# Attention kernel on eight cores: reciprocal norms spread by two DMAs through DRAM in place of eight PE transposes

## The chip, the cores and the metric

The kernel runs on the 8 cores of one Trainium2 chip. The metric is the device time of one execution in microseconds (us), taken from the slowest core. Each core has five engines that run their own instruction streams in order and meet only at semaphores: PE (TensorE, the matrix engine), DVE (VectorE), ACT (ScalarE), POOL (GpSimd) and SP (SyncE, which here only issues DMAs). SBUF is the on-chip memory of 128 partitions, PSUM the banks into which PE writes its results, DRAM the memory outside.

## The reference

The reference passes x (32 batches of 128 x 1024, float32) through four residual layers. The change concerns the first one alone, a linear attention over the context, followed by a normalisation of each column:

```python
qh = softmax(Wq @ q, axis=-2) * SCALE          # over the 64 values of a head, 8 heads
kh = softmax(Wk @ k, axis=-1)                  # over the 1024 positions
context = einsum('bhdn,bhen->bhde', kh, vh)    # per head 64 x 64
out = einsum('bhde,bhdn->bhen', context, qh)
out = Wo @ out + bo                            # 128 x 1024 for each batch
norm = maximum(sqrt(sum(out * out, axis=1)), 1e-12)   # one number for each of 1024 columns
x1 = x + out / norm * g * sqrt(128)
```

Here q is the layer norm of x over its last axis, and k = v = the context. The three later layers (a routed feed-forward, a grouped attention and a sign feed-forward) follow on x1. The change does not touch them.

## The kernel before

Each core runs the first layer for all 32 batches and keeps the row statistics of every x1 (`keep`); only the first four batches (`OWN`), the core's own, store their x1, and the later layers work on those. The first layer is the function `layer0_attention`. The tile that a batch works on is 128 partitions (the channels) by 1024 columns, in two halves of 512 columns.

The work of a batch is cut into some 50 pieces, each a small function that issues one or a few instructions. A table `AT` gives each piece a time in ticks at which it is due for batch 0; a batch is 32 ticks long (`BATCH`), and `EVERY` says which pieces come more often (every 4 ticks for each of eight column tiles, every 8 for each of four pairs). Every engine walks through the ticks, and at each tick its list in `issue(...)` fixes the order of the pieces that fall together. So the table and the lists together write out one fixed order of instructions for each engine, in which pieces of three or four batches are interleaved. Ticks are no times: at run time an engine goes on as soon as the semaphores that the next instruction waits for are there (`done(engine, semaphore, n)` waits until piece n has signalled).

Products are made exact enough by splitting each factor into a high and a low part and taking three matmuls (`product`, L89 to L91). The pieces, by engine:

- Keys: PE `make_k0..3` into `k_bank`, DVE `max_k` (L727), ACT `exp_k` (L646), DVE `turn_k` (32x32 transposes, L733), SP `shuffle_k` (16 small DMAs between SBUF tiles, L433), PE `add_to_c` (L563). DVE `invert_k` (L757, L759) takes the reciprocal of the key sums and scales it.
- Queries, once for each pair of column tiles: PE `make_q`, DVE `less_max` (L738, L741), ACT `exp_q` (L651), DVE `invert_sum` (sum L747, reciprocal `q_inv` L751), POOL `norm_q` (L488, waits for `q_inv`), PE `turn_q` (transposes, L571), ACT `copy_q` (L660, L661), POOL `low_q` (L496).
- Layer norm of x: DVE `row_stats` (L719 to L722), POOL `row_scale`, ACT `make_xn`, POOL `low_xn` (L482).
- Output: PE `mix_heads` (L582, writes `o_bank[0]`), ACT `scale_mix`, POOL `low_mix` (L501), PE `make_out0` into `o_bank[1]` and `make_out1` into `o_bank[0]`, ACT `take_out` (squares into the SBUF tile `sq`, L689, and the output with its bias into `o_sb`, traced as `a_o`).
- Norms, the part that is changed: PE `sum_squares` (L601: eight matmuls that turn `sq` into 8 columns of `o_bank[1]`, one norm square for each position, laid over partitions), DVE `floor_norm` (L764: `n_max`, the maximum with 1e-24), POOL `inverse_norm` (L506: `n_inv`, the power -0.5 of 128 x 8 numbers), PE `spread_norms0` and `spread_norms1` (L609: four transposes each, of a column of `n_inv` broadcast to 128 x 128, so that every partition gets the 512 reciprocals of a half, in `o_bank[0]` and `o_bank[1]`), DVE `scale_out0` and `scale_out1` (L769: `o` times `g` times that bank), POOL `add_x` (L511), DVE `see_x1` (L774 to L777).

The output banks thus serve one after the other as place of the mixed heads, of the output, of the norm squares and of the spread norms; `mix_heads` of the next batch waits for `scale_out0` of this one, and its `make_out0` for `scale_out1`. The tile `sq` is dead from `sum_squares` on until `take_out0` of the next batch.

SP issues, for each batch, `load_x`, `load_ctx`, `store_x1` (the first four batches), `shuffle_k` and `load_ctxT`; each waits on SP for its semaphores, and what stands behind it in SP's order waits with it.

Of the kernel before, what the change touches and what calls it, by code (L numbers as in the profile page):

```python
# [23 lines left out]
P = 128  # L24
# [3 lines left out]
DM = 1024  # L28
# [65 lines left out]
def make_identity(nc, eng, ident, made):  # L94
# [10 lines left out]
EVERY = {"norm_q": PAIR, "low_q": TILE, "turn_q": TILE, "add_to_c": TILE, "make_q": PAIR, "copy_q": TILE, "exp_q": PAIR, "invert_sum": PAIR, "less_max": PAIR}  # L105
# [3 lines left out]
    "load_x": -38, "store_x1": 79, "load_ctxT": -44, "load_ctx": -98, "shuffle_k": -14,  # L109
    "row_scale": -22, "norm_q": 4, "add_x": 76, "inverse_norm": 56, "low_q": 14, "low_xn": -17, "low_ctx": -66,  # L110
    "low_mix": 35,
    "make_out1": 50, "make_out0": 43, "turn_q": 13, "mix_heads": 34, "make_k3": -35, "add_to_c": 3, "make_k1": -50,
    "spread_norms1": 67, "spread_norms0": 63, "make_k0": -57, "make_k2": -44, "make_q": -7, "sum_squares": 55,
    "take_out0": 45, "exp_k1": -47, "high_ctx": -71, "scale_mix": 37, "take_out1": 51, "copy_q": 13, "exp_q": 0,
# [174 lines left out]
def layer0_attention(nc, sems, x_in, ctx_in, ctxT_in, opening, keep, x1_dram):  # L289
# [6 lines left out]
    with ExitStack() as ctx:  # L296
# [19 lines left out]
        def psum(name, width=HALF):  # L316
# [66 lines left out]
            sem(n) for n in ("out_made", "o_taken", "n_ready", "n_floored", "n_powed", "n_spread", "o_scaled", "x1_made"))  # L383
        block = ctx.enter_context(nc.Block())
# [26 lines left out]
        def _(sp):  # L411
# [40 lines left out]
        def _(pool):  # L452
# [60 lines left out]
            def step(u):  # L513
                issue(u, ("row_scale", row_scale), ("norm_q", norm_q), ("add_x", add_x),
                      ("inverse_norm", inverse_norm), ("low_q", low_q), ("low_xn", low_xn), ("low_ctx", low_ctx),
                      ("low_mix", low_mix))
# [4 lines left out]
        def _(pe):  # L521
# [52 lines left out]
            def mix_heads(i):  # L574
# [4 lines left out]
                done(pe, o_scaled, 2 * (i - 1))  # L579
# [24 lines left out]
            def spread_norms(i, half):  # L604

                done(pe, n_powed, i)
                for t in range(KT // 2):
                    at = half * (KT // 2) + t
                    mm = nc.tensor.transpose(o_bank[half][:, t * P:(t + 1) * P], n_inv[:, at:at + 1].to_broadcast([P, P]),  # L609
                                             ident[:, :])  # L610
                mm.then_inc(n_spread, 1)

            def step(u):
                issue(u, ("make_out1", make_out, 1), ("make_out0", make_out, 0), ("turn_q", turn_q),
                      ("mix_heads", mix_heads), ("make_k3", make_k, 3), ("add_to_c", add_to_c),
                      ("make_k1", make_k, 1), ("spread_norms1", spread_norms, 1),
                      ("spread_norms0", spread_norms, 0), ("make_k0", make_k, 0), ("make_k2", make_k, 2),
                      ("make_q", make_q_pair), ("sum_squares", sum_squares))
# [4 lines left out]
        def _(act):  # L623
# [76 lines left out]
            def step(u):  # L700
                issue(u, ("take_out0", take_out, 0), ("exp_k1", exp_k, 1), ("high_ctx", high_ctx),
                      ("scale_mix", scale_mix), ("take_out1", take_out, 1), ("copy_q", copy_q), ("exp_q", exp_q),
                      ("make_xn", make_xn), ("copy_c", copy_c), ("exp_k0", exp_k, 0), ("exp_k3", exp_k, 3),
                      ("exp_k2", exp_k, 2))
# [4 lines left out]
        def _(dve):  # L709
# [69 lines left out]
            def step(u):  # L779
                issue(u, ("max_k2", max_k, 2), ("max_k3", max_k, 3), ("row_stats", row_stats),  # L780
                      ("invert_k", invert_k), ("see_x1", see_x1), ("scale_out0", scale_out, 0),
# [1235 lines left out]
```

## Time and profile before

| | |
|---|---|
| time, median of 3 runs (lowest to highest) | 1421.62 us (1418.71 to 1608.69) |
| the profiled execution's own time | 1419.56 us |
| its span on the slowest core (core 1) | 1417.6 us |
| spans of the eight cores | 1405.9 to 1417.6 us |
| mean granted TensorE clock, by core | 0.953 to 0.961 of full speed |
| PE busy | 1288.5 us (91%), 6442 matmuls |
| DVE busy | 1140.3 us (80%), 1581 instructions |
| POOL busy | 986.3 us (70%), 771 instructions |
| ACT busy | 942.5 us (66%), 1569 instructions |
| first floor of the norms to the last | 135.0 to 1072.8 us, 32 of them |

The profile is of one execution, on the slowest of the eight cores, and its times count from the start of the span. Busy times are sums of an engine's instructions without overlap. In a timeline a row gives start, duration, engine, line of the kernel, operation, output and inputs with their shapes, and in brackets how long the engine stood idle before it and which instruction it had waited for. The first layer takes about three quarters of the span; before it weights are loaded, and behind it come the three later layers for the core's own batches.

### The profile page before, as it was taken

To read this page: it belongs to the slowest core of one execution; us is meant where nothing else is said; L and a number is where in the kernel's file an instruction comes from. 1 tells how busy PE (TensorE), PEld (TensorE's weight loads), DVE (VectorE), ACT (ScalarE), POOL (GpSimd) and SP (SyncE) were. 2 spreads that over 40 slices of the span, in tenths; PEclk is the share of its full clock that TensorE was granted. 3 is DMA by queue.
4 is the path that set the end of the run, shared out by engine and by line. 5 is a ranking of instruction groups with operands and counts; after the bars stand their busy time and mean duration, and the time that the engine had idled before them with its cause. 6 is when DMAs were issued, how large, how long until landed. Compare 5 with 4: busy or idle time off the path is not lost. (4 is left out here: it accounts for less than half of the span.)

```text
span 1417.6 us, 19445 instructions; the slowest of 8 cores (1405.9 to 1417.6 us)
## 1 busy us (share of the span) xinstructions
PE 1288.5 (91%) x6442; PEld 962.1 (68%) x6442; DVE 1140.3 (80%) x1581; ACT 942.5 (66%) x1569; POOL 986.3 (70%) x771
## 2 busy tenths in 40 slices
PE   7479999999999999999999999999993688983898
PEld 6257777777777777777777777777762466661686
DVE  3388999999999999999999999999863578984612
ACT  3357877878787887788787878878762446554410
POOL 0148999999999999999999999999893223222200
PEclk9789999999999999999999999999995599996899
DMA  8265554655454455454446545444502300155020
GB/s 259 78 148 120 154 129 120 134 130 123 107 146 105 105 126 129 117 118 135 105 108 131 128 111 134 119 105 101 120 19 82 119 30 16 38 172 193 0 74 30
DMA packets 170055, 156.57 MB, mean 110 GB/s; under 512 B 12130, under 2 KB 150180, under 8 KB 168676
## 3 DMA queue, kind: packets, MB, share of 16 engines
q1 hardware_dynamic: 169956, 155.33, 43.1%
q8 instruction: 52, 0.85, 0.2%
q14 instruction: 47, 0.39, 0.1%
HBM read 78.74 MB, written 9.44 MB: 62 GB/s over the span
## 5 line engine op out<-in xcount | busy, mean ns | idle before, releaser
L496 POOL TENSOR_TENSOR a_q_T_lo<-a_q_T_raw,a_q_T_hi 128x512 fp32r<-128x512 f32 x256 | 328.1, 1282 | 18.1 <-ACT a_q_T_raw L661 18.1
L563 PE MATMUL a_qT_and_c<-a_k_expT,a_ctxT 128*128 128x512 f32 x512 | 265.3, 600 | 0.7 <-DMA a_k_expT<-a_k_blocks 0.7
L488 POOL TENSOR_TENSOR a_q_sm<-a_q_sm,a_q_inv 128x1024 f32<-128x1024 f32 x128 | 243.8, 1905 | 7.2 <-DVE a_q_inv L751 7.1
L660 ACT CAST a_q_T_hi<-a_qT_and_c 128x512 fp32r<-128x512 f32 x256 | 150.4, 587 | 85.2 <-PE a_qT_and_c L571 82.4
L571 PEld LDWEIGHTS a_qT_and_c<-a_ident,a_q_sm 128*128 128x128 f32 x1024 | 125.6, 143 | 69.1 <-issue 61.2
L727 DVE TENSOR_REDUCE a_k_neg<-a_k_bank 128x1 f32<-128x1024 f32 x126 | 152.4, 1209 | 21.2 <-PE a_k_bank L91 21.2
L747 DVE TENSOR_REDUCE a_q_sum<-a_q_sm 128x16 f32<-128x1024 f32 x128 | 153.2, 1197 | 9.8 <-ACT a_q_sm L651 9.8
L741 DVE TENSOR_TENSOR a_q_sm<-a_q_wide,a_q_neg 128x1024 f32<-128x1024 f32 x128 | 156.7, 1225 | 4.5
L571 PE MATMUL a_qT_and_c<-a_ident,a_q_sm 128*128 128x128 f32 x1024 | 155.3, 274 | 3.9 <-ACT a_q_T_raw L661 3.9
L733 DVE STREAM_TRANSPOSE a_k_blocks<-a_k_exp 128x1024 f32<-128x1024 f32 x128 | 156.5, 1224 | 0.6 <-ACT a_k_exp L646 0.3
L646 ACT ACTIVATE a_k_exp<-a_k_bank,a_k_neg 128x1024 f32<-128x1024 f32 x126 | 142.3, 1130 | 16.1 <-DVE a_k_neg L727 16.0
L661 ACT COPY a_q_T_raw<-a_qT_and_c 128x512 f32<-128x512 f32 x256 | 152.9, 597 | 0.0
L738 DVE TENSOR_REDUCE a_q_neg<-a_q_wide 128x16 f32<-128x1024 f32 x128 | 148.7, 1162 | 1.6 <-PE a_q_wide L91 1.6
L89 PE MATMUL a_k_bank<-a_ctx_hi,a_wkT_hi 128*128 128x512 f32 x252 | 130.3, 517 | 16.7 <-ACT a_k_exp L646 11.9
L651 ACT ACTIVATE a_q_sm<-a_q_sm 128x1024 f32<-128x1024 f32 x128 | 137.2, 1072 | 8.8 <-DVE a_q_sm L741 8.8
L89 PE MATMUL a_q_wide<-a_wqT_hi,a_xn_hl_hi 128*128 128x512 f32 x256 | 111.8, 437 | 2.4 <-DVE a_q_sm L741 2.4
L563 PEld LDWEIGHTS a_qT_and_c<-a_k_expT,a_ctxT 128*128 128x128 f32 x512 | 89.1, 190 | 19.8 <-issue 6.9
L91 PE MATMUL a_q_wide<-a_wqT_hi,a_xn_hl_lo 128*128 128x512 f32 x256 | 101.7, 397 | 0.0
L91 PE MATMUL a_o_bank<-a_q_T_hi,a_mix_hl_lo 128*128 128x512 f32 x256 | 101.6, 397 | 0.0
L689 ACT ACTIVATE a_sq<-a_o_bank,a_bo 128x512 f32<-128x512 f32 x64 | 44.2, 690 | 86.0 <-PE a_o_bank L91 86.0
L90 PE MATMUL a_q_wide<-a_wqT_lo,a_xn_hl_hi 128*128 128x512 f32 x256 | 101.3, 396 | 0.0
L90 PE MATMUL a_o_bank<-a_q_T_lo,a_mix_hl_hi 128*128 128x512 f32 x256 | 101.1, 395 | 0.0
(267 smaller groups left out, 2961.2 us busy)
## 6 DMA issues: line engine op xcount, KB each, us to landing
a_k_expT<-a_k_blocks SPq DMA_DIRECT2D x512, 128.0 KB, 2.9
a_ctx_raw<-in_ctx_dram SPq DMA_DIRECT2D x32, 512.0 KB, 6.5
a_x<-in_x_dram SPq DMA_DIRECT2D x32, 512.0 KB, 5.7
a_ctxT<-in_ctx_T_dram SPq DMA_DIRECT2D x32, 512.0 KB, 4.7
b_wq_raw<-in_L_xattn_Wq_dram SPq DMA_DIRECT2D x8, 512.0 KB, 10.9
wo_raw<-in_L_xattn_Wo_dram SPq DMA_DIRECT2D x4, 1024.0 KB, 10.9
sign_raw<-in_L_ffn_sign_dram SPq DMA_DIRECT2D x4, 1024.0 KB, 19.7
kv_ctxT<-in_ctx_T_dram SPq DMA_DIRECT2D x8, 256.0 KB, 5.6
```

What stands on the lines that cost most here:

```text
L89: nc.tensor.matmul(out, lhs[0], rhs[0], start=first, stop=False)
L90: nc.tensor.matmul(out, lhs[0], rhs[1], start=False, stop=False)
L91: return nc.tensor.matmul(out, lhs[1], rhs[0], start=False, stop=last)
L488: nc.gpsimd.tensor_tensor(sm, sm, q_inv[n % 2][:, :].unsqueeze(2).to_broadcast([P, 2 * H0, D0]), ALU.mult).then_inc(q_normed, 1)
L496: nc.gpsimd.tensor_tensor(lo, raw, hi.bitcast(F32), ALU.subtract).then_inc(q_low, 1)
L563: nc.tensor.matmul(c_bank[:, :], ctxT[i % 2][:, m], k_expT[i % 2][:, m], start=(m == 0), stop=(m == KT - 1)).then_inc(c_step, 1)
L571: mm = nc.tensor.transpose(qT_bank[:, t * P:(t + 1) * P], q_sm[s // 2 % NPAIR][:, at:at + P], ident[:, :])
L661: nc.scalar.copy(raw, qT_bank[:, :]).then_inc(q_stored, 1)
L727: nc.vector.tensor_reduce(k_neg[:, t:t + 1], key_bank(i, t)[:, :], AX.X, ALU.max, negate=True).then_inc(k_maxed, 1)
L733: nc.vector.transpose(k_blocks[i % 2][:, :, t], k_exp[t % NKE][:, :].rearrange("p (b n) -> p b n", n=QUAD)).then_inc(k_turned, 1)
L741: nc.vector.tensor_tensor(q_sm[n % NPAIR][:, :].rearrange("p (h d) -> p h d", d=D0), qv, q_neg[n % 2][:, :].unsqueeze(2).to_broadcast([P, ...
L747: nc.vector.tensor_reduce(q_sum[n % 2][:, :], q_sm[n % NPAIR][:, :].rearrange("p (h d) -> p h d", d=D0), AX.X, ALU.add).then_inc(q_summed, 1)
```

## The change

The eight transposes of `spread_norms` go. In their place SP writes `n_inv` to a DRAM scratch of 2 x 1024 words (`store_norm`: 128 x 8 words, each partition's eight words 512 bytes apart) and, when that has landed, reads the row of 1024 words back into all 128 partitions of the dead tile `sq` (`spread_norms`, 512 KB into SBUF). `scale_out` takes its last factor from `sq` instead of from `o_bank`, and both halves wait for the same DMA. With that some waits change: `inverse_norm` waits until the last batch's store has read `n_inv`; `mix_heads` waits for the last batch's `take_out1` instead of its `scale_out0`, `make_out0` for its `floor_norm` instead of its `scale_out1`, and `take_out0` waits for its `scale_out1`, since `sq` is now read there. The table `AT` and all the lists of `issue` are new as well, so that the order of nearly every engine moves.

```diff
 AT = {
-    "load_x": -38, "store_x1": 79, "load_ctxT": -44, "load_ctx": -98, "shuffle_k": -14,
...
+    "shuffle_k": -18, "load_x": -39, "load_ctxT": -14, "spread_norms": 68, "store_x1": 84, "load_ctx": -96,
...
+        norm_stored = sem("norm_stored")
...
+            def store_norm(i):
+                done(sp, n_powed, i)
+                sp.dma_start(norm_dram[i % 2].rearrange("(t p) -> p t", p=P), n_inv[:, :],
+                             allow_slow_non_contiguous=True).then_inc(norm_stored, 16)
+
+            def spread_norms(i):
+
+                sp.wait_ge(norm_stored, 16 * (i + 1))
+                sp.dma_start(sq[:, :], norm_dram[i % 2].partition_broadcast(P)).then_inc(n_spread, 16)
...
             def inverse_norm(i):
                 done(pool, n_floored, i)
-                done(pool, n_spread, 2 * i - 1)
+                if i >= 1:
+                    pool.wait_ge(norm_stored, 16 * i)
...
             def mix_heads(i):
...
                 done(pe, c_copied, i)
-                done(pe, o_scaled, 2 * (i - 1))
+                done(pe, o_taken, 2 * (i - 1) + 1)
...
                 if half == 0:
                     done(pe, mix_split, i)
-                    done(pe, o_scaled, 2 * (i - 1) + 1)
+                    done(pe, n_floored, i - 1)
...
-            def spread_norms(i, half):
-
-                done(pe, n_powed, i)
-                for t in range(KT // 2):
-                    at = half * (KT // 2) + t
-                    mm = nc.tensor.transpose(o_bank[half][:, t * P:(t + 1) * P], n_inv[:, at:at + 1].to_broadcast([P, P]),
-                                             ident[:, :])
-                mm.then_inc(n_spread, 1)
...
             def take_out(i, half):
                 done(act, out_made, 2 * i + half)
                 if half == 0:
                     done(act, n_ready, i - 1)
+                    done(act, o_scaled, 2 * (i - 1) + 1)
...
             def scale_out(i, half):
                 o = o_sb[i % 2][:, half * HALF:(half + 1) * HALF]
-                done(dve, n_spread, 2 * i + half)
-                nc.vector.scalar_tensor_tensor(o, o, g_scaled[:, :], o_bank[half][:, :], ALU.mult, ALU.mult).then_inc(o_scaled, 1)
+                dve.wait_ge(n_spread, 16 * (i + 1))
+                nc.vector.scalar_tensor_tensor(o, o, g_scaled[:, :], sq[:, half * HALF:(half + 1) * HALF], ALU.mult,
+                                               ALU.mult).then_inc(o_scaled, 1)
...
+    norm_dram = nc.dram_tensor("norm_scratch", (2, DM), F32, kind="Internal").ap()
```

What the new table does to the order shows at two engines. First DVE, from the second query pair behind the floor of the norms to the output's scaling. Before, ahead of these rows stand the floor (`a_n_max`), one `max_k` and the sum and reciprocal of a pair:

```order
L738 TENSOR_REDUCE a_q_neg<-a_q_wide 128x16
L741 TENSOR_TENSOR a_q_sm<-a_q_wide,a_q_neg 128x1024
L727 TENSOR_REDUCE a_k_neg<-a_k_bank 128x1
L769 SCALAR_TENSOR_TENSOR a_o<-a_o,a_g_scaled,a_o_bank 128x512
L747 TENSOR_REDUCE a_q_sum<-a_q_sm 128x16
L751 RECIPROCAL a_q_inv<-a_q_sum 128x16
L738 TENSOR_REDUCE a_q_neg<-a_q_wide 128x16
L741 TENSOR_TENSOR a_q_sm<-a_q_wide,a_q_neg 128x1024
L733 STREAM_TRANSPOSE a_k_blocks<-a_k_exp 128x32x32
L769 SCALAR_TENSOR_TENSOR a_o<-a_o,a_g_scaled,a_o_bank 128x512
```

The same stretch of DVE in the new order; ahead of it stand the floor, the two instructions of `invert_k` and the four of `row_stats`:

```order
L743 TENSOR_REDUCE a_q_neg<-a_q_wide 128x16
L746 TENSOR_TENSOR a_q_sm<-a_q_wide,a_q_neg 128x1024
L752 TENSOR_REDUCE a_q_sum<-a_q_sm 128x16
L756 RECIPROCAL a_q_inv<-a_q_sum 128x16
L738 STREAM_TRANSPOSE a_k_blocks<-a_k_exp 128x32x32 x2
L732 TENSOR_REDUCE a_k_neg<-a_k_bank 128x1
L743 TENSOR_REDUCE a_q_neg<-a_q_wide 128x16
L746 TENSOR_TENSOR a_q_sm<-a_q_wide,a_q_neg 128x1024
L752 TENSOR_REDUCE a_q_sum<-a_q_sm 128x16
L756 RECIPROCAL a_q_inv<-a_q_sum 128x16
L774 SCALAR_TENSOR_TENSOR a_o<-a_o,a_g_scaled,a_sq 128x512 x2
L732 TENSOR_REDUCE a_k_neg<-a_k_bank 128x1
```

The two halves of `scale_out` (`a_o`) stood with five instructions between them; now they follow one another, right behind a reciprocal `q_inv`.

On POOL, the rows from the power of the norms (`a_n_inv`) on, before:

```order
L506 TENSOR_TENSOR a_n_inv<-a_n_max,a_minus_half 128x8
L496 TENSOR_TENSOR a_q_T_lo<-a_q_T_raw,a_q_T_hi 128x512
L488 TENSOR_TENSOR a_q_sm<-a_q_sm,a_q_inv 128x1024
L496 TENSOR_TENSOR a_q_T_lo<-a_q_T_raw,a_q_T_hi 128x512
L465 TENSOR_TENSOR a_ctx_lo<-a_ctx_raw,a_ctx_hi 128x1024
L496 TENSOR_TENSOR a_q_T_lo<-a_q_T_raw,a_q_T_hi 128x512
L501 TENSOR_TENSOR a_mix_hl_lo<-a_mix_hl_raw,a_mix_hl_hi 128x512
L488 TENSOR_TENSOR a_q_sm<-a_q_sm,a_q_inv 128x1024
```

And in the new order, the end of that stretch, up to the addition of x (`a_o<-a_x,a_o`; ahead of it stand the power, two `low_q`, `low_mix` and `row_scale`):

```order
L501 TENSOR_TENSOR a_q_sm<-a_q_sm,a_q_inv 128x1024
L509 TENSOR_TENSOR a_q_T_lo<-a_q_T_raw,a_q_T_hi 128x512 x2
L501 TENSOR_TENSOR a_q_sm<-a_q_sm,a_q_inv 128x1024
L495 TENSOR_TENSOR a_xn_hl_lo<-a_xn_hl_raw,a_xn_hl_hi 128x1024
L509 TENSOR_TENSOR a_q_T_lo<-a_q_T_raw,a_q_T_hi 128x512
L525 TENSOR_TENSOR a_o<-a_x,a_o 128x1024
```

`norm_q` (`a_q_sm`) was followed by a `low_q` (`a_q_T_lo`), the subtraction of one column tile; the second one here, which waits for the same reciprocal that DVE's pair follows, now has `low_xn` (`a_xn_hl_lo`) right behind it. On SP a batch's order is now `load_x`, `load_ctx`, `store_norm`, `spread_norms`, the sixteen DMAs of `shuffle_k`, `load_ctxT`, and for the first four batches `store_x1`.

## Rows read from the trace of the kernel before

All rows are of core 1, the slowest.

**Rows 1.** Windows: us; busy PE, PEld, DVE, ACT, POOL; clock; DMA share, GB/s.
```profile
400.00:800.00 400.00, 400.00 (x2080) 300.04 (x2079) 374.02 (x481) 318.16 (x532) 369.38 (x273) 1.00 0.50 120
```

**Rows 2.** Waits, 300 to 1000 us: us in total, times, longest.
```profile
DVE a_n_max L764 <- PE a_o_bank L601: 27.0, 23, 1.2
...
DVE a_k_neg L727 <- PE a_k_bank L91: 6.1, 23, 0.3
...
DVE a_q_sum L747 <- ACT a_q_sm L651: 3.7, 22, 0.2
```

**Rows 3.** Timeline of DVE, the floor of the norms.
```profile
134.97 0.17 DVE L764 TENSOR_SCALAR a_n_max<-a_o_bank 128x8 f32<-128x8 f32 x1 [2.19 <-PE a_o_bank L601]
...
597.63 0.17 DVE L764 TENSOR_SCALAR a_n_max<-a_o_bank 128x8 f32<-128x8 f32 x1 [1.17 <-PE a_o_bank L601]
...
998.58 0.17 DVE L764 TENSOR_SCALAR a_n_max<-a_o_bank 128x8 f32<-128x8 f32 x1 [1.17 <-PE a_o_bank L601]
```

**Rows 4.** Timeline of PE, one group of the transposes.
```profile
607.20 0.60 PE L609 MATMUL a_o_bank<-a_ident,a_n_inv 128*128 128x128 f32 x4
607.64 0.60 PE L571 MATMUL a_qT_and_c<-a_ident,a_q_sm 128*128 128x128 f32 x4
```

**Rows 5.** Timeline of DVE, 605 to 618 us.
```profile
605.89 0.25 DVE L751 RECIPROCAL a_q_inv<-a_q_sum 128x16 f32<-128x16 f32 x1
606.06 1.16 DVE L738 TENSOR_REDUCE a_q_neg<-a_q_wide 128x16 f32<-128x1024 f32 x1
...
609.56 0.71 DVE L769 SCALAR_TENSOR_TENSOR a_o<-a_o,a_g_scaled,a_o_bank 128x512 f32<-128x512 f32 x1
...
617.01 0.60 DVE L759 TENSOR_SCALAR a_k_inv<-a_k_inv 128x4 f32<-128x4 f32 x1
```

**Rows 6.** Timeline of POOL, 596 to 618 us.
```profile
597.88 1.65 POOL L506 TENSOR_TENSOR a_n_inv<-a_n_max,a_minus_half 128x8 f32<-128x8 f32 x1 [0.36 <-DVE a_n_max L764]
...
609.68 1.91 POOL L488 TENSOR_TENSOR a_q_sm<-a_q_sm,a_q_inv 128x1024 f32<-128x1024 f32 x1
...
615.68 1.90 POOL L488 TENSOR_TENSOR a_q_sm<-a_q_sm,a_q_inv 128x1024 f32<-128x1024 f32 x1
```

**Rows 7.** Timelines of DVE and POOL in two later stages.
```profile
1110.14 0.42 DVE L1532 SCALAR_TENSOR_TENSOR b_z<-b_zt,b_z 128x256 f32<-128x256 f32 x1
...
1210.33 1.20 DVE L1532 SCALAR_TENSOR_TENSOR b_z<-b_zt,b_z 128x256 f32<-128x256 f32 x1 [0.20 <-ACT b_zt L1303]
...
1210.21 1.04 POOL L1074 TENSOR_TENSOR b_prob<-b_prob,b_s_inv 128x512 f32<-128x512 f32 x1 [2.82 <-DVE b_s_inv L1605]
...
1306.08 2.35 POOL L1758 TENSOR_TENSOR c_o_hl_lo<-c_o,c_o_hl_hi 128x1024 fp32r<-128x1024 f32 x1 [6.15 <-ACT c_o_hl_hi L1832]
1314.55 2.90 POOL L1758 TENSOR_TENSOR c_o_hl_lo<-c_o,c_o_hl_hi 128x1024 fp32r<-128x1024 f32 x1 [6.11 <-ACT c_o_hl_hi L1832]
...
1312.85 2.35 DVE L1885 TENSOR_TENSOR wide_weights<-wo_raw,c_wo_hi 128x1024 fp32r<-128x1024 f32 x2
...
1315.12 3.41 DVE L1885 TENSOR_TENSOR wide_weights<-wo_raw,c_wo_hi 128x1024 fp32r<-128x1024 f32 x1
```

**Rows 8.** DMA issues: KB of each, median us from issue to landing.
```profile
a_k_expT<-a_k_blocks SPq DMA_DIRECT2D x512, 128.0 KB, 2.9
...
a_ctxT<-in_ctx_T_dram SPq DMA_DIRECT2D x32, 512.0 KB, 4.7
...
x_scratch<-a_o SPq DMA_DIRECT2D x4, 512.0 KB, 2.9
```

**Rows 9.** Timeline of SP, the shuffle of one batch.
```profile
618.78 10.26 SPq L433 DMA_DIRECT2D a_k_expT<-a_k_blocks  x16
```

**Rows 10.** Timelines of POOL and DVE, the last batch.
```profile
1073.03 1.65 POOL L506 TENSOR_TENSOR a_n_inv<-a_n_max,a_minus_half 128x8 f32<-128x8 f32 x1 [5.89 <-DVE a_n_max L764]
...
1075.88 1.60 DVE L769 SCALAR_TENSOR_TENSOR a_o<-a_o,a_g_scaled,a_o_bank 128x512 f32<-128x512 f32 x2 [2.93 <-PE a_o_bank L609]
```

More of the change, by code:

```diff
@@ L104 @@
 TILE, PAIR, BATCH = TICKS, 2 * TICKS, KT * TICKS
-EVERY = {"norm_q": PAIR, "low_q": TILE, "turn_q": TILE, "add_to_c": TILE, "make_q": PAIR, "copy_q": TILE, "exp_q": PAIR, "invert_sum": PAIR, "less_max": PAIR}
+EVERY = {"low_q": TILE, "norm_q": PAIR, "add_to_c": TILE, "make_q": PAIR, "turn_q": TILE, "copy_q": TILE, "exp_q": PAIR, "invert_sum": PAIR, "less_max": PAIR}
 AT = {
-    "load_x": -38, "store_x1": 79, "load_ctxT": -44, "load_ctx": -98, "shuffle_k": -14,
[L110 to L114, printed above, removed]
[4 rows of a table removed]
+    "shuffle_k": -18, "load_x": -39, "load_ctxT": -14, "spread_norms": 68, "store_x1": 84, "load_ctx": -96,
+    "store_norm": 64,
+    "low_ctx": -76, "inverse_norm": 63, "low_mix": 36, "low_xn": -17, "low_q": 15, "add_x": 81, "row_scale": -26,
+    "norm_q": 6,
+    "add_to_c": -1, "make_q": -9, "mix_heads": 34, "make_out1": 52, "make_k3": -36, "make_out0": 44, "turn_q": 12,
+    "make_k2": -45, "make_k1": -50, "make_k0": -60, "sum_squares": 59,
+    "take_out0": 50, "exp_k1": -47, "exp_k3": -30, "make_xn": -19, "exp_k2": -41, "copy_q": 14, "scale_mix": 37,
+    "exp_q": 1, "take_out1": 50, "high_ctx": -84, "copy_c": 27, "exp_k0": -52,
+    "turn_k1": -49, "row_stats": -36, "see_x1": 82, "floor_norm": 55, "max_k1": -53, "invert_sum": -3,
+    "less_max": -12, "max_k2": -46, "scale_out1": 71, "turn_k0": -51, "turn_k2": -35, "turn_k3": -34, "invert_k": 26,
+    "scale_out0": 70, "max_k0": -63, "max_k3": -43,
 }
@@ L286, in _, with layer0_attention @@
                              stop=True).then_inc(route_ready, 1)
-def layer0_attention(nc, sems, x_in, ctx_in, ctxT_in, opening, keep, x1_dram):
+def layer0_attention(nc, sems, x_in, ctx_in, ctxT_in, opening, keep, x1_dram, norm_dram):
     with ExitStack() as ctx:
@@ L442, in step @@
             def step(u):
-                issue(u, ("load_x", load_x), ("store_x1", store_x1), ("load_ctxT", load_ctxT),
-                      ("load_ctx", load_ctx), ("shuffle_k", shuffle_k))
+                issue(u, ("shuffle_k", shuffle_k), ("load_x", load_x), ("load_ctxT", load_ctxT),
+                      ("spread_norms", spread_norms), ("store_x1", store_x1), ("load_ctx", load_ctx),
+                      ("store_norm", store_norm))
             sems.zero_before(nc)
@@ L513, in step @@
             def step(u):
-                issue(u, ("row_scale", row_scale), ("norm_q", norm_q), ("add_x", add_x),
-                      ("inverse_norm", inverse_norm), ("low_q", low_q), ("low_xn", low_xn), ("low_ctx", low_ctx),
-                      ("low_mix", low_mix))
+                issue(u, ("low_ctx", low_ctx), ("inverse_norm", inverse_norm), ("low_mix", low_mix),
+                      ("low_xn", low_xn), ("low_q", low_q), ("add_x", add_x), ("row_scale", row_scale),
+                      ("norm_q", norm_q))
             steps(step)
@@ L700, in step @@
             def step(u):
[L701 to L704, printed above, removed]
+                issue(u, ("take_out0", take_out, 0), ("exp_k1", exp_k, 1), ("exp_k3", exp_k, 3),
+                      ("make_xn", make_xn), ("exp_k2", exp_k, 2), ("copy_q", copy_q), ("scale_mix", scale_mix),
+                      ("exp_q", exp_q), ("take_out1", take_out, 1), ("high_ctx", high_ctx), ("copy_c", copy_c),
+                      ("exp_k0", exp_k, 0))
             steps(step)
@@ L779, in step @@
             def step(u):
[L780 to L785 removed]
+                issue(u, ("turn_k1", turn_k, 1), ("row_stats", row_stats), ("see_x1", see_x1),
+                      ("floor_norm", floor_norm), ("max_k1", max_k, 1), ("invert_sum", invert_sum),
+                      ("less_max", less_max), ("max_k2", max_k, 2), ("scale_out1", scale_out, 1),
+                      ("turn_k0", turn_k, 0), ("turn_k2", turn_k, 2), ("turn_k3", turn_k, 3),
+                      ("invert_k", invert_k), ("scale_out0", scale_out, 0), ("max_k0", max_k, 0),
+                      ("max_k3", max_k, 3))
             steps(step)
```

15 lines of the change are left out of this document (5 added, 10 removed), and 4 rows, old and new, of the table AT.

## The prediction

> **What bounds the kernel now.** I read the windows first. Between 400 and 800 us PE is busy all 400 us at a granted clock of 1.00, which is the 2.4 GHz level, while DVE is busy 374.0 us (93%) and POOL 369.4 (92%) [rows 1]. A busy PE is not yet a PE without slack, so the waits came next. Between 300 and 1000 us DVE waited 27.0 us for PE's sum of squares, 6.1 us for PE's key banks and 3.7 us for ACT, 36.8 us in all [rows 2], and PE has no such row. So PE is the bound of these batches, and DVE follows closely behind it. The period comes from the floor of the norms (`a_n_max`), which runs once a batch: from 134.97 to 998.58 us lie 28 batches, 863.6 / 28 = 30.84 us each [rows 3]. After that the batches run out, and the last one ends as a chain of its own: its power starts at 1073.03 [rows 10]. Per batch DVE waits 36.8 / 700 x 30.84 = 1.62 us, so its own work is 30.84 - 1.62 = 29.22 us.
>
> **What is removed.** Two groups of four transposes leave PE. One group holds it from 607.20 to 607.64, which is 0.44 us [rows 4], and the other is of the same form, so 0.87 us a batch go. PE's floor becomes 30.84 - 0.87 = 29.97 us. That is the whole gain that can be had: 28 x 0.87 = 24 us, 1.7%. What is late next is DVE with 29.22 us, less than a microsecond under PE. So the sum turns on whether the change adds work to DVE.
>
> **What is added on DVE.** `scale_out` now multiplies two SBUF tiles (`o` and `sq`); before, the second factor lay in PSUM. Its duration beside a busy POOL was 0.71 us: at 609.56 it runs over POOL's `norm_q` at 609.68, and neither is stretched [rows 5, 6]. With two SBUF inputs the trace shows something else. The same kind of instruction, SCALAR_TENSOR_TENSOR of line 1532, took 0.42 us at 1110.14 with POOL idle, and 1.20 us at 1210.33, when POOL had begun an operation at 1210.21 that ran until 1211.25 [rows 7]. And in the last stage POOL's subtraction, 2.35 us by itself (1306.08), took 2.90 at 1314.55, when the second of two DVE subtractions of SBUF tiles was still running (1312.85 + 2.35 = 1315.20); DVE's next one, normally 2.35 / 2 = 1.2 us, then took 3.41, because POOL had come ahead of it [rows 7]. So such a pair doesn't overlap; who asks first goes first, and they take turns.
>
> The Trainium skill says the same as a rule (SBUF — State Buffer, section Who interferes with whom): a VectorE instruction with two SBUF inputs shares a read port with GpSimd instructions that read SBUF, one of them holds it for its whole length, and the other waits. It speaks against this change, and the three stretched rows agree with it (1.20 for 0.42, 2.90 for 2.35, 3.41 for 1.2). By that rule the sum below holds; if each half were served like a PSUM operand, the third rival holds.
>
> Now the order. Both `scale_out` stand right behind the reciprocal `q_inv` (the new DVE order, shown with the change), and POOL's next operation, `norm_q`, waits for just that reciprocal. A DVE instruction starts 0.17 us after a reciprocal begins [rows 5], and POOL starts about 0.08 us after a DVE result ends (0.25 us after `a_n_max` begins at 597.63, which lasts 0.17) [rows 3, 6], so 0.33 us after that reciprocal began. So `scale_out0` goes first, `norm_q` asks during it and is next, 1.90 us [rows 6], and `scale_out1` waits for it. The pair ends after 0.71 + 1.90 + 0.6 = 3.2 us where it took 1.4: +1.8 us on DVE a batch. POOL loses some 1.2 us, which it can bear (8% idle). The bounds of this term: 0, if POOL is elsewhere (the 609.56 row), and 4.3 us, if both halves wait for an operation (1.90 and 2.35, rows 6 and 7). I take 1.8, since the order gives it.
>
> DVE's work becomes 29.22 + 1.8 = 31.0 us. It will still wait a little for PE, because `max_k3` now follows a `make_k3` that stands behind `sum_squares`, while `make_k2` waits for a maximum behind the held-up pair. The bounds are 0 and the 1.62 us of before; I take 0.5, nearer to 0 as PE has gained 0.87 us. So the period is 31.5 us, +0.7 a batch, 28 x 0.7 = +19 us. For the batches after 998.58, as they run out, I take 0.
>
> **The two DMAs.** `store_norm` moves 128x8 single words of 4 bytes with a stride in DRAM, 1024 pieces. The trace shows no such store. A 512 KB store of `x1` lands after 2.9 us, and so does one of the sixteen shuffle DMAs, of 256 pieces of 512 bytes [rows 8]. Sixteen of those issue in 10.26 us [rows 9], 0.64 each, so 768 further pieces add some 2 us: I take 5.1 us, with 2.9 below, and 13 us above (all sixteen, 4096 pieces, 10.26 + 2.9). `spread_norms` reads 512 KB like `load_ctxT`, 4.7 us [rows 8]. With a wake of SP before each the chain takes 0.1 + 5.1 + 0.1 + 4.7 = 10.0 us behind `inverse_norm`.
>
> There is a page on that too. The Trainium skill (DMA: Bandwidth & Descriptors, section Anatomy of one DMA) fits about 2.0 us plus bytes / 436e3, for DMAs issued by GpSimd; by it the two would take an estimated 2.0 and 3.2 us. The row of 4.7 us for 512 KB speaks for a slower one, and by the page the sum would be lower by some 5 us, at the tail alone.
>
> Is the chain hidden? In before 11.93 us lie from `a_n_max` at 597.63 to the second `scale_out` at 609.56 [rows 3, 5]. In the new order row statistics, `invert_k` and a transpose come in between and a maximum and a `scale_out` leave, net one piece of about 1.2 us, so about 13.1 us. Off that go 0.25 until POOL starts and 1.65 for its power [rows 6]: 11.2 us are there for 10.0. So it is hidden by 1.2 us, with DVE's own work as cover. On SP nothing suffers: `spread_norms` waits there for the store with only `shuffle_k` behind it, whose key tiles are turned later than that and needed half a batch later. `take_out0`, which now waits for `scale_out1`, stands behind `exp_k1` on ACT, which needs a maximum that DVE takes after the pair anyway: nothing.
>
> At the end nothing hides the chain. In the last batch the power ends at 1073.03 + 1.65 = 1074.7 and the first `scale_out` starts at 1075.88 [rows 10], 1.2 us later. Now it is 10.0: +8.8 us, bounds +6 and +17.
>
> **The sum.** 19.3 + 8.8 = +28 us on the profiled execution's 1419.6, so 1447.7; the median shown is 2.1 higher, so 1450 us, +2.0%. About 2% is also what a measurement of this kernel can tell from no change, so the forecast stands on that edge.
>
> **Rivals.**
> First, the chain comes late. If the store lands after more than 6.3 us, `scale_out0` finds `norm_q` already running, waits for its 1.9 us, and `scale_out1` then waits for `low_xn`, an operation of 2.35 us like that of rows 7: some 2.5 us more than in the forecast, a period of 34 us, 28 x 3.2 + 11 = +101, 1522 us. For it speaks that 1024 words of 4 bytes are the most finely cut transfer of the kernel; against it the 1.2 us of cover.
> Second, `invert_k` now comes 0.2 us behind `a_n_max`, beside POOL's power. Its tiny tensor_scalar already lasts 0.60 us at 617.01, until POOL's `norm_q` of 615.68 has ended [rows 5, 6]. If the power starts first it waits 1.65 us: +1.1 a batch on the forecast, 32.6 us, 28 x 1.8 + 9 = +59, 1481 us. Against it: `norm_q` often still holds POOL then, and the scalar goes before the power.
> Third, the port costs nothing, because POOL runs late or is idle there. Then PE is the bound again, 29.97 us: -24.4 + 8.8 = -15.6, 1406 us. For it speak POOL's own waits; against it that `norm_q` waits for the instruction right ahead of the pair.
> Fourth, DVE never waits for PE: 31.0 us, +5 + 9 = 1436 us, the forecast without its 0.5.
>
> **How the numbers follow.** Forecast with the fourth rival 0.47 (1432 to 1465), first 0.17, second 0.15, third 0.15; 0.06 for what I don't see, half of it to each side. Low is 1403, just under the third, and high 1515, just short of the first's own value. Over 2% slower is above 1450: half of the forecast's share, the first and the second, 0.55 with half of the unseen. Over 2% faster would need more than all of PE's gain: 0.04. Within 2%: 0.41.
>
> **What would show it.** In the changed profile the period of `a_n_max` should be 31 to 32 us, PE should be busy 95 to 98%, and the rows of `scale_out` should split into about 0.7 and about 2.5 us. `norm_q` should follow right behind the first one, with its duration stretched by about half a microsecond. If both rows read 0.7 the port is not the matter. If `scale_out` waits for a DMA the first rival holds; if `invert_k` takes 1.6 us, the second. A store that lands in 3 us or in 8 would move only the tail or all batches.

## The result, and the profile after

The changed kernel takes 1966.85 us (median of 4 runs, 1962.5 to 1970.7) where the kernel before, run beside it, takes 1421.62 (1418.71 to 1423.38): a ratio of 1.384, 95% interval 1.379 to 1.389. The forecast was 1450 us, with a range up to 1515; the loss is 545 us in place of 28. Some executions run slow, with the cores of a die at a lower granted clock: the times here are of fast runs (of a single one for e2, e3 and e5 to e12), the traces of e2, e11 and e12 are of slow ones, and the kernel before, run beside e13 to e15, took 1421 to 1425 us or 1440 to 1443, a spread that their ratios carry.

The windows and the waits of the changed kernel, core 3, in the columns of [rows 1, 2]:

```profile
400.00:800.00 400.00, 257.64 (x1216) 188.72 (x1216) 231.58 (x300) 193.57 (x329) 230.83 (x169) 0.83 0.49 88
```
```profile
DVE a_o L774 <- DMA a_sq<-norm_scratch: 282.4, 17, 19.4
DVE a_q_neg L743 <- PE a_q_wide L91: 31.6, 17, 2.7
DVE a_k_neg L732 <- PE a_k_bank L91: 9.7, 17, 0.6
```

No engine is the bound any more: PE is busy 64% where it was busy all the time [rows 1]. Between 400 and 1200 us DVE waited 16.6 us in each of 17 batches for the load that spreads the norms. Over the whole kernel it is 549.5 us in 32 waits, as the costliest groups say:

```profile
L774 DVE SCALAR_TENSOR_TENSOR a_o<-a_o,a_g_scaled,a_sq 128x512 f32<-128x512 f32 x64 | 45.3, 748 | 549.5 <-DMA a_sq<-norm_scratch 549.5
```

One batch on DVE, POOL and SP (start, duration, engine, line; in brackets the idle time before and its releaser):

```profile
766.85 0.16 DVE L769 TENSOR_SCALAR a_n_max<-a_o_bank 128x8 f32<-128x8 f32 x1
...
779.38 0.25 DVE L756 RECIPROCAL a_q_inv<-a_q_sum 128x16 f32<-128x16 f32 x1
796.58 1.41 DVE L774 SCALAR_TENSOR_TENSOR a_o<-a_o,a_g_scaled,a_sq 128x512 f32<-128x512 f32 x2 [16.94 <-DMA a_sq<-norm_scratch]
```
```profile
767.08 1.65 POOL L520 TENSOR_TENSOR a_n_inv<-a_n_max,a_minus_half 128x8 f32<-128x8 f32 x1
```
```profile
768.76 0.38 SPq L441 DMA_DIRECT2D norm_scratch<-a_n_inv  x1
791.05 0.33 SPq L447 DMA_DIRECT2D a_sq<-norm_scratch  x1
791.47 10.31 SPq L435 DMA_DIRECT2D a_k_expT<-a_k_blocks  x16
```

The power ends at 768.73, the store is issued at 768.76, and SP gets past its wait for it only at 791.05: 22.3 us. The load then takes 5.5, until the pair starts at 796.58. Of these 27.8 us the 10.9 from the end of the power until the last reciprocal ends are covered by DVE's own work; the rest is the wait of 16.9. The DMA view of the store's time shows where it goes (40 slices of 0.56 us):

```profile
DMA  1160000000000000000000000000000000000000
...
DMA packets 1048, 0.03 MB, mean 1 GB/s; under 512 B 1045, under 2 KB 1045, under 8 KB 1046
```

All 1024 words have passed the DMA engines within the first 1.7 us. For the other 20 the DMA engines are idle and SP waits for the words to be reported as written. The period of the floor is 47.68 us (28 batches from 142.40 to 1477.47), against 30.84 [rows 3].

### The profile page after: what moved, and what is told of

Read it like the earlier page. It is cut to its first block and busy times, and to the rows that moved or that the text cites. A ratio compares the mean times of both kernels' runs of the same rounds, so it can differ in the third digit from the quotient of the medians.

```text
span 1968.9 us, 19024 instructions; the slowest of 8 cores (1920.3 to 1968.9 us)
## 1 busy us (share of the span) xinstructions
PE 1332.9 (68%) x6186; PEld 981.7 (50%) x6186; DVE 1130.0 (57%) x1581; ACT 929.1 (47%) x1569; POOL 989.3 (50%) x771
## 5 line engine op out<-in xcount | busy, mean ns | idle before, releaser
L774 DVE SCALAR_TENSOR_TENSOR a_o<-a_o,a_g_scaled,a_sq 128x512 f32<-128x512 f32 x64 | 45.3, 748 | 549.5 <-DMA a_sq<-norm_scratch 549.5
L89 PEld LDWEIGHTS a_k_bank<-a_ctx_hi,a_wkT_hi 128*128 128x128 f32 x252 | 55.1, 219 | 478.3 <-ACT a_k_exp L650 461.9
L525 POOL TENSOR_TENSOR a_o<-a_x,a_o 128x1024 f32<-128x1024 f32 x32 | 74.8, 2338 | 420.8 <-DVE a_o L774 420.8
L743 DVE TENSOR_REDUCE a_q_neg<-a_q_wide 128x16 f32<-128x1024 f32 x128 | 154.2, 1205 | 60.3 <-PE a_q_wide L91 60.3
L89 PE MATMUL a_q_wide<-a_wqT_hi,a_xn_hl_hi 128*128 128x512 f32 x256 | 153.3, 599 | 0.0
L738 DVE STREAM_TRANSPOSE a_k_blocks<-a_k_exp 128x1024 f32<-128x1024 f32 x128 | 148.0, 1193 | 0.2
L89 PE MATMUL a_o_bank<-a_q_T_hi,a_mix_hl_hi 128*128 128x512 f32 x256 | 123.8, 483 | 0.2 <-issue 0.2
L91 PE MATMUL a_k_bank<-a_ctx_hi,a_wkT_lo 128*128 128x512 f32 x252 | 114.0, 452 | 0.0
## 6 DMA issues: line engine op xcount, KB each, us to landing
wo_raw<-in_L_xattn_Wo_dram SPq DMA_DIRECT2D x4, 1024.0 KB, 11.5
```

The costliest lines, as they stand in the source:

```text
L89: nc.tensor.matmul(out, lhs[0], rhs[0], start=first, stop=False)
L91: return nc.tensor.matmul(out, lhs[1], rhs[0], start=False, stop=last)
L743: nc.vector.tensor_reduce(q_neg[n % 2][:, :], qv, AX.X, ALU.max, negate=True).then_inc(q_maxed, 1)
```

## The experiments

**Without the chain.** e1 takes both DMAs out, e2 the load, e3 the store.

```diff
-  dve.wait_ge(n_spread, 16 * (i + 1))
+  done(dve, n_powed, i)                          # e1; store_norm and spread_norms are not issued
+  dve.wait_ge(norm_stored, 16 * (i + 1))         # e2; spread_norms is not issued
-  sp.wait_ge(norm_stored, 16 * (i + 1))
+  done(sp, n_powed, i)                           # e3; store_norm is not issued, the load reads x_in[i % 2, 0]
```

> Left out: the spreading of the norms; the output's scaling reads the squares that lie in the tile, and waits for the power on GpSimd instead of a DMA. The new order of the instructions stays. Theory A (the two DMAs behind the power are the whole loss, and the order costs little): the period falls from about 48 us to 30 to 31.5 us, the time to 1395 to 1450 us; with the forecast's port term of 1.8 us a batch it is near 1440, without it near 1400. Rival C (the new order itself stalls the engines): the time stays above 1600 us.

> Left out: the load that spreads the norms; the output's scaling waits for the store to DRAM alone. Theory A1 (the 1024 writes of single words are slow, about 9 to 10 us a core, and those of two cores follow one another): the scaling still comes some 9 to 22 us behind the store's issue, the period is 40 to 45 us, the time about 1750 to 1850 us. Rival A2 (the load of one 4 KB row into 128 partitions is the slow one): the store lands within 5 us, and the time is that of the kernel without both DMAs, within 2%.

> Left out: the store; the load comes right behind the power and reads one 4 KB row of x in place of the norms into all 128 partitions. Theory A1 (the store is slow, and the load is only slow while stores of the neighbouring core are on their way): the load lands in 5 to 7 us, hidden behind the engine's own work, and the time is that of the kernel without both DMAs, within 2%. Rival A2 (the load is slow): it lands 13 us or more after its issue in many batches, and the time is above 1600 us.

e1: 1435.35 us, ratio to before 1.013 (1.003 to 1.024). The chain is the loss, the new order is not. e3: 1439.59 us, and the load lands in 3.9 us: the load alone costs next to nothing. e2: 1541.96 us, between what the two theories said; the reason is told with e8. In e1 the forecast's port shows undisturbed, first DVE, then POOL:

```profile
657.05 0.25 DVE L753 RECIPROCAL a_q_inv<-a_q_sum 128x16 f32<-128x16 f32 x1
657.22 2.97 DVE L771 SCALAR_TENSOR_TENSOR a_o<-a_o,a_g_scaled,a_sq 128x512 f32<-128x512 f32 x2
```
```profile
657.38 2.26 POOL L500 TENSOR_TENSOR a_q_sm<-a_q_sm,a_q_inv 128x1024 f32<-128x1024 f32 x1 [1.30 <-DVE a_q_inv L753]
659.61 2.79 POOL L494 TENSOR_TENSOR a_xn_hl_lo<-a_xn_hl_raw,a_xn_hl_hi 128x1024 fp32r<-128x1024 f32 x1
```

The pair takes 2.97 us where it takes 1.41 with POOL idle (796.58 above); `norm_q` comes during the first half and is stretched from 1.90 [rows 6] to 2.26, `low_xn` from 2.4 to 2.79. The period is 31.27 us (875.7 / 28).

**What makes the store slow.** e4 writes whole 32-byte pieces, e6 to e10 change how many words are written and where.

```diff
 e4:  norm_dram[i % 2].rearrange("(p t) -> p t", p=P)          # and scale_out reads sq with a stride of 8 words
 e6:  norm_dram[i % 2].rearrange("(t p s) -> p t s", p=P, s=P)[:, :, 0]     # words 512 bytes apart
 e10: norm_dram[i % 2].rearrange("(t p s) -> p t s", p=P, s=16)[:, :, 0]    # words 64 bytes apart
 e9:  norm_dram[i % 2].rearrange("(p t s) -> p t s", p=P, s=2)[:, 0:KT, 0]  # 8 words in 64 bytes, then 512 apart
 e7:  norm_dram[i % 2].rearrange("(t p) -> p t", p=P)[:, 0:KT // 2], n_inv[:, 0:KT // 2]
 e8:  store as in the change; sp.wait_ge(norm_stored, ...) ahead of a marker DMA; scale_out waits for n_powed
```

> Nothing is left out: the store writes each partition's eight words side by side, 128 pieces of 32 bytes in place of 1024 of 4, and the output's scaling reads the spread row with a stride of 32 bytes. Theory A1 with a price per piece: the store lands in 2.5 to 5 us, the chain of both DMAs is 8 to 11 us and nearly hidden, and the time is 1400 to 1480 us. Rival (a price per written block or a fixed delay of small writes, whatever their number): the store still takes 9 us or more and the time stays above 1700 us. Rival (a strided second operand is slow on the vector engine): the scaling takes clearly over 0.75 us a half.

> The 1024 words are stored 512 bytes apart in DRAM, each in a block of its own; the load reads a row of x in place of the norms (left out: the right factors). Theory A1a (what costs is the number of pieces): the store still takes 9 to 22 us and the time stays within 5% of the changed kernel's 1967 us. Rival A1b (what costs is that 16 words share one 64-byte block and each write of a word waits for the one before): the store lands within 5 us and the time falls below 1500 us.

> Half of the words are stored, 512 pieces; the load reads a row of x in place of the norms (left out: half of the store, the right factors). Theory A1a (a price per piece): the store takes 4.5 to 11 us, the wait of the scaling falls by about 10 us a batch, and the time is 1570 to 1690 us. Rival (a fixed delay of a store of single words): 9 to 22 us stay, and the time is above 1850 us.

> Left out: the load of the norms and every wait of the engines for the store; only SP waits for it ahead of the shuffles and marks its landing with a DMA of 512 bytes, so the cores are free to drift apart. Theory D (the stores of two neighbouring cores, 0 and 1, 2 and 3 and so on, share one path to DRAM): a store that meets no store of the neighbour lands after 9 to 10 us, one that is overlapped takes up to 20, and once a pair has drifted apart all of its stores are short. Rival (each store takes 9 to 22 us by itself, at random): long stores occur without an overlap too. The time is between that of the run without both DMAs, 1435 us, and that of the store alone, 1540 us.

> The 1024 words are stored so that the eight words of a partition lie 8 bytes apart in one 64-byte line, and the lines 512 bytes apart; the load reads a row of x (left out: the right factors). In the changed kernel 16 words share a line and 128 a stretch of 512 bytes; stored 512 bytes apart the store took 2.9 us, densely about 11.5 us when no neighbour was storing. Theory L (words of one 64-byte line wait for each other, some 0.6 us each): 8 words a line, the store takes 4.5 to 7 us. Rival B (what is shared is larger, 512 bytes or more, and 128 words wait for each other there): with 8 words in 512 bytes the store takes 2.4 to 3.5 us. Either way the chain is hidden or nearly so, 1435 to 1480 us.

> The 1024 words are stored 64 bytes apart, each in a line of its own, 8 in 512 bytes; the load reads a row of x (left out: the right factors). Theory L and rival B both: 2.4 to 4 us for the store, as with 512 bytes, and 1435 to 1455 us. A third theory (a whole DRAM row or channel of some KB is what is shared) would leave it at 6 us or more.

The DMA issues of e4, e6, e10, e9 and e7, in this order (KB, median us to landing on the profiled core):

```profile
norm_scratch<-a_n_inv SPq DMA_DIRECT2D x32, 4.0 KB, 1.4
```
```profile
norm_scratch<-a_n_inv SPq DMA_DIRECT2D x32, 4.0 KB, 3.1
```
```profile
norm_scratch<-a_n_inv SPq DMA_DIRECT2D x32, 4.0 KB, 2.8
```
```profile
norm_scratch<-a_n_inv SPq DMA_DIRECT2D x32, 4.0 KB, 9.6
```
```profile
norm_scratch<-a_n_inv SPq DMA_DIRECT2D x32, 2.0 KB, 11.6
```

| run | pieces | in 64 bytes | store, neighbour not storing (median, stores) | time, us |
|---|---|---|---|---|
| e4 | 128 of 32 B | 2 | 1.4 | 1476.37 |
| e6 | 1024 of 4 B | 1 | 2.9 (166) | 1442.33 |
| e10 | 1024 of 4 B | 1 | 2.8 (108) | 1462.5 |
| e9 | 1024 of 4 B | 8 | 6.1 (6) | 1705.89 |
| e7 | 512 of 4 B | 16 | 9.7 (22) | 1691.23 |
| e8 | 1024 of 4 B | 16 | 11.5 (206) | 1564.01 |

The fourth column (but for e4's, its issue row) is worked out from SP's rows on all eight cores, 256 stores a run: from a store's issue to the next DMA of SP, which waits for it, and only stores during which the other core of the pair had none under way; each core's times count from its own first row, and the cores are taken to have started together. The number of pieces is not what costs: 1024 words 64 bytes apart land in 2.8 us, 1.4 more than e4's 128 pieces, and half as many words, packed, take 9.7. The time goes with the words that share 64 bytes: 1, 8 and 16 of them take 2.8, 6.1 and 11.5 us, about half a microsecond for each further word. So A1a falls, and so does B, by which e9 should have taken 3.5 us at most; L agrees with all six rows. The lone stores of e9 are only six, but those that met a store of the neighbour keep the order: medians of 3.0 us in e6, 3.4 in e10, 10.2 in e9, 10.9 in e7 and 18.0 in the changed kernel, where all 256 met one. What happens in the memory was not seen, only that a store is reported the later, the more of its words share 64 bytes; smaller blocks were not tried.

The times were forecast worse than the stores. e9 was to hide its chain and end at 1480 us at most, but 250 of its 256 stores met a neighbour's, and store and load together (medians of 9.6 and 8.2 us on the profiled core) outlast the cover. e7 ends just above its range, and e10 7 us above its own: between 400 and 1000 us it runs like e6, before that its granted clock is 0.89 where e6 has 1.00. e4's time is not the price of its store alone, as the strided factor makes the pair of scalings 3.85 us where e1 has 2.97.

e8 shows the second factor. SP's rows of cores 6 and 7, at the start, when both store at once, and later on core 7, when the cores have drifted apart:

```profile
144.29 0.38 SPq L441 DMA_DIRECT2D norm_scratch<-a_n_inv  x1
153.17 0.57 SPq L447 DMA_DIRECT2D seen_scratch<-in_x_dram  x1
```
```profile
145.73 0.38 SPq L441 DMA_DIRECT2D norm_scratch<-a_n_inv  x1
163.90 0.57 SPq L447 DMA_DIRECT2D seen_scratch<-in_x_dram  x1
...
569.44 0.38 SPq L441 DMA_DIRECT2D norm_scratch<-a_n_inv  x1
578.02 0.55 SPq L447 DMA_DIRECT2D seen_scratch<-in_x_dram  x1
```

Together, one store takes 8.9 and the other 18.2 us; alone, core 7's takes 8.6 here, its shortest. Of the 256 stores the 206 without an overlap took 7.6 to 15.6 us, 11.5 in the median. Of the other 50 most overlapped only in part (median 11.9), but in the nine rounds in which a pair's stores began within 3.5 us of each other, the later one took 16.0 to 20.8. It goes by pairs: in those same microseconds cores 0 and 4 began first in their pairs and took 10.8 and 10.1, cores 1 and 5 16.5 and 17.4.

In e2 nothing ties the two cores together: they drift apart, the store hides, nearly, behind DVE's 10.9 us, and DVE waits for it in 16 of 32 batches only, 64.0 us in all. In e8 no engine waits for the store at all, only SP does, and yet the time is 1564.01 us, above its range. PE and DVE now wait for the loads that stand behind the store in SP's order, and these land late. Of core 7, two of the costliest groups and two DMA issues:

```profile
L578 PE MATMUL a_qT_and_c<-a_k_expT,a_ctxT 128*128 128x512 f32 x512 | 278.5, 626 | 86.5 <-DMA a_ctxT<-in_ctx_T_dram 86.5
L725 DVE BATCH_NORM_STATS2 a_ln_stats<-a_x 128x6 f32<-128x512 f32 x64 | 41.0, 682 | 80.7 <-DMA a_x<-in_x_dram 80.7
```
```profile
a_x<-in_x_dram SPq DMA_DIRECT2D x32, 512.0 KB, 10.5
a_ctxT<-in_ctx_T_dram SPq DMA_DIRECT2D x32, 512.0 KB, 10.2
```

In e1 the same loads land after 3.7 and 4.2 us and neither engine waits for them. Core 7's load of x at 591.83, for one, was issued while core 6's store of 591.18 was under way. So a store of packed words also goes with slow loads next door, besides holding SP; how much of the 129 us each of the two costs was not separated.

In the changed kernel a core whose store lands early does not get ahead: core 3's of 1053.17 landed after 8.97 us, its load then took 19.3, while core 2's store of 1053.98 took 20.4 and its load 6.5, and both cores scale at about 1081. So they stay in step and meet again in every batch. That this lock-in comes from the memory that the pair shares fits the rows; it was not tried with one core idle.

**The port.** e5 gives the scaling a PSUM operand. With it the next batch's output product must wait for the scaling again.

```diff
-  g_scaled[:, :], sq[:, half * HALF:(half + 1) * HALF]     # from e1
+  g_scaled[:, :], o_bank[1][:, :]
-  done(pe, n_floored, i - 1)
+  done(pe, o_scaled, 2 * (i - 1) + 1)
```

> Left out: the spreading of the norms, as in the run without both DMAs; and the output's scaling takes its last factor from a PSUM bank (what lies in it, not the norms) in place of the SBUF tile, so the next batch's first output product waits for the scaling again. Theory P (an instruction of the vector engine with two SBUF inputs takes turns with GpSimd): each half takes 0.7 us again, the norm of the queries 1.9 us, the period falls from 31.27 us to 30.0 to 30.4 us, the floor of the matrix engine, and the time is 25 to 40 us below the run without both DMAs. Rival (the pair is slow because of its place behind the reciprocal, whatever its operands): 2.97 us a pair and a period of 31.3 us stay.

The pair took 1.31 us and `norm_q` was not stretched (at most 1.93 us), as P said. The time was to fall by 25 to 40 us against e1 and rose to 1618.76, because PE now waited 5.6 us a batch:

```profile
PE a_o_bank L89 <- DVE a_o L771: 89.3, 16, 5.6
```

So e5 shows the mechanism and not its price. e11 to e15 repair the store without touching the scaling, so that the norms of eight neighbouring columns lie in one partition: e11 by strided weights of `sum_squares`, e13 by a strided output of the squares on ACT. e12, e14 and e15 also move the pair.

```diff
 e11: sq[:, :].rearrange("c (p t) -> c t p", t=KT)[:, t]      # weights of sum_squares; the store as in e4
 e13: nc.scalar.activation(sq[:, :].rearrange("c (t p) -> c p t", p=P)[:, half * 64:(half + 1) * 64], ...)
 e12, e14: e11 and e13 with "scale_out0": 68, "scale_out1": 68 in AT
 e15: e13 with both scale_out between the sum and the reciprocal of invert_sum
```

> Nothing is left out: the sums of squares take every eighth column as their weights, so that a partition holds the norms of eight neighbouring columns; the store then writes 128 pieces of 32 bytes and the row lies in its natural order, and the output's scaling reads it without a stride. The store takes 1.4 us as with the strided scaling, and the pair of scalings 2.97 us instead of 3.86: period 31.3 us, and with 5 to 8 us at the last batch 1437 to 1450 us, 1 to 2% above the kernel before. Rival (a strided load of weights is slow on the matrix engine): eight loads of clearly over 0.2 us and a period of 32 us or more.

> As the run before, and both scalings stand ahead of the sum of a query pair, two instructions earlier, where GpSimd sat idle for 1.3 us waiting for the reciprocal. Theory P: the pair takes 1.4 to 2 us, GpSimd loses its idle time there, the period is 30.0 to 30.7 us and the time 1400 to 1425 us, from 1.5% faster than the kernel before to equal. Rival (the norm of the queries then comes late and the matrix engine waits for it, so that the order gives back what the port cost): 31 us and more, 1430 us and above.

> Nothing is left out: ScalarE writes the squares in the order in which the sums need them (a stride of 512 bytes in its output), so that a partition holds the norms of eight neighbouring columns, the store writes 128 pieces of 32 bytes, and neither the weights nor the scaling are strided. If the store was the whole loss beside the new order: store 1.4 us, pair of scalings 2.97 us, period 31.3 us, and with 5 to 8 us at the last batch 1437 to 1450 us, 1 to 2% above the kernel before. Rival (the strided output of ScalarE is slow): the squares take over 0.9 us a half; ScalarE has the room for it, and the period stays below 31.8 us.

> As the run before, and both scalings stand ahead of the sum of a query pair, two instructions earlier, where GpSimd waits for the reciprocal. Theory P (the vector engine and GpSimd take turns at one port): the pair takes 1.4 to 2 us in place of 2.97, the period falls from 31.3 to between 30.0 and 30.7 us, and the time to 1400 to 1430 us. Rival (GpSimd's norm of the queries then comes late, and what the port cost comes back as a wait of the matrix engine): 31 us and more, 1435 us and above.

> As e13, with both scalings between the sum of a query pair and its reciprocal; GpSimd's next work waits for that reciprocal. Theory P: the pair takes 1.4 to 2.1 us in place of 2.94 to 2.97, GpSimd's operations around it are not stretched, the period falls from 31.1 to 31.3 us to 30.3 to 30.8 us and the time to 1412 to 1432 us. Rival (the period of the changed order is set by something else, the pair is only late): the pair gets shorter, and the period stays at 31 us or above, the time at 1438 us or above.

e11 (1550.85 us) and e12 (1511.78) missed by far, through a side effect on PE. The sums of squares of e11, core 3, and the windows (columns of [rows 1]) behind them:

```profile
723.28 3.73 PE L614 MATMUL a_o_bank<-a_ones,a_sq 128*128 128x1 f32 x16
```
```profile
721.00:724.00 3.00, 3.00 (x15) 2.38 (x15) 2.97 (x5) 2.40 (x5) 3.00 (x3) 1.00 0.06 25
...
727.00:730.00 3.00, 3.00 (x10) 2.32 (x10) 0.21 (x1) 0.00 (x0) 1.63 (x1) 0.50 0.00 0
```

A strided load of weights takes 0.335 us in place of 0.192, and the sums of a batch 3.73 in place of the changed kernel's 1.84 (at 810.55). After these 3.7 us of loads and one-column matmuls the granted clock is 0.50, the 1.2 GHz level, for some 3 us, and DVE and ACT stand idle behind PE.

e13 takes 1441.27 us, ratio 1.010 (1.003 to 1.018), as forecast: store 1.4 us, pair 2.97, period 31.29; its strided squares take 1.18 us a half for 0.69, which ACT has room for. e14 takes 1440.29 us, above the range of its theory P: the pair came to a place where POOL was busy as well, and took 2.94. e15 takes 1425.2 us, ratio 0.994 (0.988 to 1.000). DVE and POOL of e14, then of e15:

```profile
712.65 2.94 DVE L774 SCALAR_TENSOR_TENSOR a_o<-a_o,a_g_scaled,a_sq 128x512 f32<-128x512 f32 x2
```
```profile
712.04 3.00 POOL L508 TENSOR_TENSOR a_q_T_lo<-a_q_T_raw,a_q_T_hi 128x512 fp32r<-128x512 f32 x2
```
```profile
709.75 1.41 DVE L778 SCALAR_TENSOR_TENSOR a_o<-a_o,a_g_scaled,a_sq 128x512 f32<-128x512 f32 x2
```
```profile
711.40 1.90 POOL L500 TENSOR_TENSOR a_q_sm<-a_q_sm,a_q_inv 128x1024 f32<-128x1024 f32 x1 [2.87 <-DVE a_q_inv L760]
```

With POOL waiting, the pair takes 1.41 us (2.0 in other batches), the period falls to 30.64 us and the time by 16 us against e13. e14 moved the pair too, but onto a busy POOL, and gained nothing; so the 16 us are the port's price here. No version here is clearly faster than the kernel before.

## Why the prediction was wrong

- **The bound, and what is removed.** Without the chain (e1) the period is 31.27 us; the forecast was 31.5. DVE waits 0.55 us a batch for PE's key banks (10.5 us in 19 waits of e1), for the 0.5 taken. What the transposes' 0.87 us alone would give back was not isolated: with the port out of the way e15 comes to 30.64, not to the 29.97 worked out for PE.
- **The port.** 2.97 us for a pair that was worked out as 3.2. It does not show in the changed kernel itself, where POOL has run out of work before the pair starts: its halves take 0.74 to 0.75 us, and the row of about 2.5 us that the forecast named is missing.
- **The store: the step that failed.** The forecast took 5.1 us, counted by pieces from the shuffle DMAs, with 13 at most. In the changed kernel it took 8.8 to 24.4 us, 18.0 in the median of all cores. The count was wrong in kind, not only in size: 1024 pieces land in 2.8 us when each has a line of its own. What the runs show in its place is a price by words that share a line (11.5 us for 16 of them) and by the neighbour's store (up to 24.4). The rows that the count was drawn from write whole rows of 512 bytes and more [rows 8], the shuffle's into SBUF at that, and no row of before has words side by side in one line, nor two cores that store to such lines at once. So the upper end was no bound. (Its own terms, 2.9 and three times 0.64, add up to 4.8 and not 5.1, which changes nothing here.)
- **The load** was put at 4.7 us: 3.7 to 4.3 us in e3, e4 and e13. In the changed kernel it takes 5.0 to 19.3, the longer the earlier the core's own store is reported. That it slows down with the neighbour's store was no term of the sum.
- **Is it hidden?** The cover was worked out as 11.2 us and is 10.9. Of the chain, 10.0 us in the forecast and 27.8 in the batch shown, 16.9 come out on DVE. That nothing suffers on SP does not hold for such a store either: in e8, where SP alone waits for it, 129 us more than in e1.
- **The last batch** was put at +8.8 us. From the last floor to the end e13 and e15, whose store is short, take 7.4 and 7.3 us more than before, e1 0.4 more, the changed kernel 28.2.
- **The first rival** had the place and the condition (a store over 6.3 us) but the wrong price. It priced a late chain by the port, 2.5 us a batch, where a late chain costs all that exceeds the cover. The second did not come: the scalar of `invert_k` takes 0.19 us in the median of the changed kernel and 0.62 in e1's, about the 0.61 of before.
- **The sum.** The period rose by 16.84 us, 28 x 16.84 = 471; up to the first floor +7.4 (e1 without the chain has +8.9, so this goes with the order, for which the forecast had no term), from the 29th floor (1477.47, before 998.58 [rows 3]) to the last (1595.85, before 1072.8) +44.2, and behind it +28.2, together the 551 by which the spans differ. The port is no part of it. PE stands idle from about 784 us on, and when it starts again at 800.41 the granted clock is 0.50, the 1.2 GHz level: its matmuls of 512 columns take 0.63 us until about 804.4, where they took 0.39 before the wait. DVE waits another 1.9 us a batch for PE's queries (31.6 / 17). (The share given to over 2% slower adds up to 0.585, not 0.55.)

The Trainium skill (DMA: Bandwidth & Descriptors, section Anatomy of one DMA) says, for DMAs issued by GpSimd, that the semaphore comes only when the last byte is confirmed in the target memory, and that this can be surprisingly long for DRAM. The trace agrees, for a DMA of SP: 1.7 us of packets, 22.3 until the wait ends. The Trainium skill (DMA: Bandwidth & Descriptors, section Specifications) has transfers below 512 bytes cost a read and a write back. That speaks for a loss here, but e6 and e10 show that short words by themselves are cheap, 2.9 and 2.8 us. The Trainium skill (HBM Reference, section Specifications) says that the two cores of a domain share its bandwidth. e8 agrees that neighbours disturb each other (8.9 and 18.2 us); what it is that they share for these 4 KB was not seen.

## What to carry to other kernels

Price a store by its addresses: here each further word that shared 64 bytes cost about half a microsecond, and a neighbour core's store came on top. Lay the data out so that few pieces share a line: the same 4 KB in pieces of 32 bytes took 1.4 us. Look, too, at what stands behind such a store in its queue. Price a late chain by all that exceeds its cover, and give an operation that the trace does not show an upper end only if a row of the same kind bears it. Where two engines share a port, look for the moment at which the other one is waiting for you.

## What was not expected of the hardware

- A store of 4 KB can take 1.4, 2.8 or 11.5 us while the other core of the pair stores none, by its layout alone.
- Two cores of a pair that each wait for their store and a load behind it stay in step: in the changed kernel their floors lie mostly within 2 us of each other, in e2, which has the store alone, mostly 10 us or more apart (cores 0 and 1 near 609 and 621 us).
- Strided weight loads, 1.9 us more of PE's time a batch, made e11 over 100 us slower than e13, and the granted clock fell behind them; how much of it is the clock's was not separated.
